# A six-phase fp32 transformer kernel: the first layer in couples of batches, and two expert products in f32r parts

### What does this kernel compute?

```python
    # x: (16, 512, 128) float32, T = 512 tokens per batch
    x = x + _layernorm(_L0_attn_ref(_layernorm(x, axis=-1), A, B, W, b), axis=-1)     # the first layer
    x = x + _layernorm(_L0_ffn_ref(_layernorm(x, axis=-1), ...), axis=-1)             # attention, then experts
    x = x + _layernorm(_L1_attn_ref(_layernorm(x, axis=-1), ...), axis=-1)            # spectral scan
    x = x + _layernorm(_L1_ffn_ref(_layernorm(x, axis=-1), ...), axis=-1)             # SwiGLU
    return x

    def _L0_attn_ref(x, A, B, W, b):
        u = jnp.einsum('bld,nd->bln', x, B)
        aa = jnp.broadcast_to(A, u.shape)
        def combine(c1, c2):
            a1, b1 = c1
            a2, b2 = c2
            return (a1 * a2, a2 * b1 + b2)
        _, h = jax.lax.associative_scan(combine, (aa, u), axis=1)
        return jnp.einsum('bln,on->blo', h, W) + b

    # in _L0_ffn_ref, per token, behind the attention: four experts, weighted by the two best gates
        o0 = _gelu(xf @ e0_up.T) @ e0_down.T
        o1 = jax.nn.silu(xf @ e1_w1.T) * (xf @ e1_w2.T) @ e1_down.T
        o2 = _gelu(_gelu(_gelu(xf @ e2_l1.T) @ e2_l2.T) @ e2_l3.T) @ e2_l4.T
        o3 = _gelu(_gelu(xf @ e3_down.T) @ e3_up.T) @ e3_out.T
        moe = wts[:, 0:1] * o0 + wts[:, 1:2] * o1 + wts[:, 2:3] * o2 + wts[:, 3:4] * o3
```

### What was edited?

In the first layer the pipeline over 16 batches, rolled in a loop, becomes an unrolled one over 8 couples of batches. VectorE no longer normalises x: ScalarE does, with scale and offset, into XL. The normalisation of y is one ScalarE pass instead of two. The bias product had one fp32 row of 512 columns; now it has three bf16 rows, which VectorE makes once from b (high, middle and low part). The outputs y have four banks instead of two. X is loaded couple by couple ahead of the constants, and half of the fill of K goes from GpSimd to ScalarE. In the expert layer e2b and e3b become three f32r products each. ScalarE evaluates the GELU of e2a, e3a and e2b twice, once to fp32 and once rounded to f32r, and VectorE subtracts chunk by chunk. VectorE's cast of G2 goes. The weights of e2b and e3b are split once at the start of the layer.

In the diff of the first layer the lines taken out are left out; they are the ones printed above.

```diff
...
+    minus_mean, ve, rstd, offset = (sb(f"s1_{x}", [P, 2, COUPLES, PER]) for x in ("minus_mean", "ve", "rstd", "offset"))
...
+    xT_bank, u_bank, y_bank = bank[0:2], bank[2:4], bank[4:8]
...
+            sp.dma_start(couple(X, 0), couple(x_dram, 0)).then_inc(x_in[0], 16)
+            sp.dma_start(ident, io["consts"][:, COLS["ident"][0]:COLS["ident"][1]]).then_inc(ident_in, 16)
+            sp.dma_start(BT[:, :], io["BT"][:, :]).then_inc(loaded, 16)
+            sp.dma_start(couple(X, 1), couple(x_dram, 1)).then_inc(x_in[1], 16)
+            sp.dma_start(b_rows[:, :], bcast_rows(io["b"], 3)).then_inc(b_in, 16)
+            sp.dma_start(Acol[:, :], column(io["A"])).then_inc(loaded, 16)
+            sp.dma_start(WT[:, :], io["WT"][:, :]).then_inc(loaded, 16)
+            for k in range(2, COUPLES):
+                sp.dma_start(couple(X, k), couple(x_dram, k)).then_inc(x_in[k], 16)
+            sp.dma_start(const[:, P:NCONST], io["consts"][:, P:NCONST]).then_inc(rest_in, 16)
             loads = list(weight_loads(w, io))
             for dst, src in loads:
                 sp.dma_start(dst, src).then_inc(weights_in, 16)
...
 
         @block.vector
         def _(dve):
...
+            def stats_of(sources, k, n):
+                for j, src in enumerate(sources):
+                    nc.vector.bn_stats(stats[:, j, :], src)
+                dve.drain()
+                for j in range(PER):
+                    nc.vector.bn_aggr(moments[:, n, PER * k + j, :], stats[:, j, :])
+                dve.drain()
+                return nc.vector.tensor_scalar(ve[:, n, k, :], moments[:, n, PER * k:PER * (k + 1), 1], LN_EPS, None, ALU.add)
+
+            def bias_parts():
+                dve.wait_ge(b_in, 16)
+                dve.wait_ge(ident_in, 16)
+                left = (b_rows[:, :], b_left[:, 0, :], b_left[:, 1, :])
+                for n in range(3):
+                    nc.vector.tensor_copy(b_parts[:, n, :], left[n])
+                    dve.drain()
+                    if n < 2:
+                        nc.vector.tensor_tensor(left[n + 1], left[n], b_parts[:, n, :], ALU.subtract)
+                        dve.drain()
+                for n in range(3):
+                    nc.vector.tensor_scalar(b_parts[:, n, :], b_parts[:, n, :], ident[0:3, n:n + 1], None, ALU.mult)
+                dve.drain()
+                nc.vector.tensor_tensor(b_parts[:, 3, :], b_parts[:, 0, :], b_parts[:, 1, :], ALU.add)
+                dve.drain()
+                nc.vector.tensor_tensor(b_parts[:, 3, :], b_parts[:, 3, :], b_parts[:, 2, :], ALU.add).then_inc(parts_ready, 1)
+
+            def x_stats(k):
+                dve.wait_ge(x_in[k], 16)
+                stats_of([X[:, PER * k + j, :] for j in range(PER)], k, 0).then_inc(var1, 1)
+
+            def scan(k):
+                for b in (2 * k, 2 * k + 1):
+                    dve.wait_ge(u_ready, b + 1)
+                    if b >= 4:
+                        dve.wait_ge(y_ready, b - 3)
+                    nc.vector.tensor_tensor_scan(h[:, b % 4, :], Acol[:, :].to_broadcast([P, T]), u_bank[b % 2][:, :], 0.0, ALU.mult,
+                                                 ALU.add).then_inc(h_ready, 1)
+
+            def y_stats(k):
+                dve.wait_ge(y_ready, 2 * k + 2)
+                stats_of([y_bank[(2 * k + j // NT) % 4][:, j % NT * D:(j % NT + 1) * D] for j in range(PER)], k, 1).then_inc(var2, 1)
+
+            nc.vector.memset(minus_half[:, :], -0.5)
+            nc.vector.memset(ones[:, :], 1.0).then_inc(filled, 1)
+            for step in range(COUPLES + 2):
+                if step == 2:
+                    dve.wait_ge(loaded, 48)
+                if step >= 2:
+                    scan(step - 2)
+                if step < COUPLES:
+                    x_stats(step)
+                if step == 1:
+                    bias_parts()
+                if step >= 2:
+                    y_stats(step - 2)
 
         @block.gpsimd
         def _(pool):
...
+            nc.gpsimd.memset(attn["K"][32:SHIFTED, :, :, :], 1.0)
+            pool.drain()
+            pool.wait_ge(filled, 1)
+
+            def invert(k, n):
+                nc.gpsimd.tensor_tensor(rstd[:, n, k, :], ve[:, n, k, :], minus_half[:, 0:PER], ALU.pow)
+                nc.gpsimd.tensor_scalar(minus_mean[:, n, k, :], moments[:, n, PER * k:PER * (k + 1), 0], -1.0, None, ALU.mult)
                 pool.drain()
...
+                return nc.gpsimd.tensor_tensor(offset[:, n, k, :], minus_mean[:, n, k, :], rstd[:, n, k, :], ALU.mult)
+
+            def invert_x(k):
+                pool.wait_ge(var1, k + 1)
+                invert(k, 0).then_inc(inverted1, 1)
+
+            def invert_y(k):
+                pool.wait_ge(var2, k + 1)
+                invert(k, 1).then_inc(inverted2, 1)
+
+            def add(k):
+                pool.wait_ge(z_ready, k + 1)
+                nc.gpsimd.tensor_tensor(couple(X, k), couple(X, k), couple(XL, k), ALU.add).then_inc(added, 1)
+
+            for step in range(COUPLES + 4):
+                if 3 <= step < COUPLES + 3:
+                    invert_y(step - 3)
+                if step >= 4:
+                    add(step - 4)
+                if step < COUPLES:
+                    invert_x(step)
 
         @block.scalar
         def _(act):
...
+            act.wait_ge(filled, 1)
+            for p in range(2):
+                nc.scalar.activation(attn["K"][96:64 + SHIFTED, p, :, :].rearrange("r a t -> r (a t)"),
+                                     minus_half[96:64 + SHIFTED, 0:1].to_broadcast([SHIFTED - 32, PAIRS * T]), ACT.Identity, scale=0.0, bias=1.0)
+
+            def normalise_x(k):
+                act.wait_ge(inverted1, k + 1)
+                for j in range(PER):
+                    last = nc.scalar.activation(XL[:, PER * k + j, :], X[:, PER * k + j, :], ACT.Identity, scale=rstd[:, 0, k, j:j + 1],
+                                                bias=offset[:, 0, k, j:j + 1])
+                last.then_inc(xl_ready, 1)
+
+            def copy_xT(b):
                 act.wait_ge(turned, b + 1)
...
+                if b >= 4:
+                    act.wait_ge(u_ready, b - 3)
+                nc.scalar.activation(xT[:, b % 4, :], xT_bank[b % 2][:, :], ACT.Copy).then_inc(xT_ready, 1)
+
+            def normalise_y(k):
+                act.wait_ge(inverted2, k + 1)
+                for j in range(PER):
+                    last = nc.scalar.activation(XL[:, PER * k + j, :], y_bank[(2 * k + j // NT) % 4][:, j % NT * D:(j % NT + 1) * D], ACT.Identity,
+                                                scale=rstd[:, 1, k, j:j + 1], bias=offset[:, 1, k, j:j + 1])
                 last.then_inc(z_ready, 1)
 
...
+            def attention_constants():
+                act.wait_ge(rest_in, 16)
+                for n, name in enumerate(("ident", "ident_swapped")):
+                    nc.scalar.activation(attn["identb"][:, n, :], const_part(const, name), ACT.Copy)
+                for n, name in enumerate(("mask", "mask_swapped")):
+                    nc.scalar.activation(attn["maskb"][:, n, :], const_part(const, name), ACT.Copy)
+
+            for step in range(1, COUPLES + 3):
+                if step <= COUPLES:
+                    normalise_x(step - 1)
+                    copy_xT(2 * step - 2), copy_xT(2 * step - 1)
+                if step == COUPLES:
+                    attention_constants()
+                if 3 <= step:
+                    normalise_y(step - 3)
 
         @block.tensor
         def _(pe):
...
+            pe.wait_ge(ident_in, 16)
+
+            def turn(k):
+                pe.wait_ge(xl_ready, k + 1)
+                for b in (2 * k, 2 * k + 1):
+                    if b >= 2:
+                        pe.wait_ge(xT_ready, b - 1)
+                    for t in range(NT):
+                        last = nc.tensor.transpose(xT_bank[b % 2][:, t * P:(t + 1) * P], XL[:, b * NT + t, :], ident)
+                    last.then_inc(turned, 1)
+
+            def project(k):
+                for b in (2 * k, 2 * k + 1):
+                    pe.wait_ge(xT_ready, b + 1)
+                    if b >= 2:
+                        pe.wait_ge(h_ready, b - 1)
+                    nc.tensor.matmul(u_bank[b % 2][:, :], BT[:, :], xT[:, b % 4, :], start=True, stop=True).then_inc(u_ready, 1)
+
+            def output(k):
+                if k >= 2:
+                    pe.wait_ge(z_ready, k - 1)
+                for b in (2 * k, 2 * k + 1):
+                    nc.tensor.matmul(y_bank[b % 4][:, :], ones[:, :], b_parts[:, 3, :].unsqueeze(1).to_broadcast([3, NT, D]),
+                                     start=True, stop=False)
+                    pe.wait_ge(h_ready, b + 1)
+                    for t in range(NT):
+                        last = nc.tensor.matmul(y_bank[b % 4][:, t * P:(t + 1) * P], h[:, b % 4, t * P:(t + 1) * P], WT[:, :],
+                                                start=False, stop=(t == NT - 1))
+                    last.then_inc(y_ready, 1)
+
```

(111 more changed lines are left out.)

7 lines of the change are left out of this document (removed).

### What does the profiler show before the change?

How to read it: one execution, slowest core, us unless ns; L and a number is a source line. 1 busy time by engine, 2 the same in 40 slices (tenths; PEclk the granted TensorE clock), 3 DMA queues, 4 the chain that set the end, 5 groups by cost and what they waited for, 6 DMA issues and landing times. The chain is left out here.

```text
span 1589.7 us, 35511 instructions
## 1 busy us (share of the span) xinstructions
PE 1294.8 (81%) x10424; PEld 794.8 (50%) x10424; DVE 1131.9 (71%) x3663; ACT 893.7 (56%) x1795; POOL 637.6 (40%) x849
## 2 busy tenths in 40 slices
PE   4885774699999999999988799999999575164996
PEld 1443332344444444444443678877887432044885
DVE  6766775777877787778772567776776668894773
ACT  2444776267777777777767344444444385055663
POOL 5546775233333333333333212222232360065665
PEclk8767998599999999999999899999999886556999
DMA  7000355012111111111110000000000000000011
GB/s 191 17 0 15 139 193 180 5 37 63 52 55 57 54 49 56 57 58 51 58 38 2 1 1 1 1 1 0 0 0 1 1 1 1 0 1 1 28 33 47
DMA packets 43503, 61.46 MB, mean 39 GB/s; under 512 B 6420, under 2 KB 31000, under 8 KB 43416
## 3 DMA queue, kind: packets, MB, share of 16 engines
q1 hardware_dynamic: 43416, 60.42, 11.8%
HBM read 38.12 MB, written 21.50 MB: 37 GB/s over the span
## 5 line engine op out<-in xcount | busy, mean ns | idle before, releaser
L946 DVE TENSOR_REDUCE a_neg<-bank 128x1 f32<-128x384 f32 (+3 forms) x768 | 421.5, 595 | 115.6 <-PE bank L830 112.7
L919 ACT ACTIVATE a_E<-bank 128x512 f32<-128x512 f32 (+2 forms) x768 | 362.9, 529 | 154.5 <-PE bank L815 147.3
L987 POOL TENSOR_SCALAR_AFFINE_SELECT a_E<-a_E 128x512 f32<-128x512 f32 x256 | 162.2, 634 | 304.1 <-ACT a_E L919 303.1
L822 PE MATMUL bank<-K,Q 48*128 48x128 bf16 (+3 forms) x1024 | 159.6, 311 | 56.3 <-DVE a_neg L946 38.1
L871 PE MATMUL bank<-a_E,V 128*9 128x512 f32 (+3 forms) x2048 | 186.6, 437 | 0.0
L815 PE MATMUL bank<-Q,K 51*128 51x512 bf16 (+3 forms) x1024 | 160.1, 307 | 17.5 <-ACT a_E L919 8.3
L830 PE MATMUL bank<-maskb,identb 64*128 64x128 bf16 x2048 | 141.6, 223 | 0.0
L815 PEld LDWEIGHTS bank<-Q,K 51*128 51x128 bf16 x1024 | 48.5, 93 | 185.8 <-ACT a_E L919 124.9
L830 PEld LDWEIGHTS bank<-maskb,identb 64*128 64x128 bf16 x2048 | 107.5, 99 | 36.7 <-issue 3.1
L1154 ACT ACTIVATE e_G<-bank 128x512 f32<-128x512 f32 x112 | 61.6, 595 | 100.8 <-PE bank L1110 55.4
L1125 PEld LDWEIGHTS bank<-down,e_H 128*128 128x128 f32 x768 | 93.2, 192 | 10.3 <-issue 7.7
(11 more groups left out here) (277 smaller groups left out, 2814.0 us busy)
## 6 DMA issues: line engine op xcount, KB each, us to landing
qk_parts<-q_parts SPq DMA_DIRECT2D x16, 768.0 KB, 5.2
Q<-qk_parts SPq DMA_DIRECT2D x64, 96.0 KB
K<-qk_parts SPq DMA_DIRECT2D x64, 96.0 KB
v_ones<-q_v SPq DMA_DIRECT2D x16, 288.0 KB, 6.1
V<-v_ones SPq DMA_DIRECT2D x16, 288.0 KB, 5.1
Q<-qk_parts SPq DMA_DIRECT2D x64, 64.0 KB
K<-qk_parts SPq DMA_DIRECT2D x64, 64.0 KB
out<-X SPq DMA_DIRECT2D x16, 256.0 KB, 2.3
```

What stands on the lines that cost most here:

```text
L822: return nc.tensor.matmul(bank_of_max(("max", g, 2 * k + x, 0))[:, at:at + wide], Q[rows, mp, h // 2, qt * P:(qt + 1) * P], K[rows, mp, h ...
L919: nc.scalar.activation(E[g % 2][kt][:, heads[0]:heads[-1] + 1:2, :], bank_of_score(("score", g, 2 * k + x, 0))[:, 0:len(heads) * wide].rea ...
L946: nc.vector.tensor_reduce(out=neg[:, 1 - p, qt, x, pair:pair + nh], in_=bank_of_max(("max", g, 2 * k + x, 0))[:, 0:nh * wide].rearrange("p ...
L987: nc.gpsimd.affine_select(out=E[g % 2][kt][:, :, 0:P], in_=E[g % 2][kt][:, :, 0:P], compare_op=ALU.is_ge, fill=0.0, base=0, pattern=[[0, G ...
```

### How fast was the old version?

| what | before |
|---|---|
| three timed runs, us | 1590.46, 1595.04, 1596.71 (median 1595.04) |
| the profiled execution's own time, us | 1592.59 |
| its span, us | 1589.7 |
| busy share of the span | TensorE 81%, VectorE 71%, ScalarE 56%, GpSimd 40% |
| first layer: first statistics of X, last addition to X ends, us from the start | 14.96, 131.46 |
| qkv layer's first statistics, us | 132.00 |
| expert layer: TensorE starts e2b of three successive batches, us | 899.27, 922.01 and, twelve batches on, 1194.79 |
| one batch there: the last matmul of e2a runs until, ScalarE's GELU of it (2 x 595 ns on 128x512) runs, VectorE frees from the gate weights, TensorE starts e2b, us | 1192.47, 1192.51 to 1193.59, 1193.25, 1194.79 |
| clock granted to TensorE, mean of the span | 0.899 of full speed |

### What was expected?

The first layer was taken as bound by the engine-to-engine chain, the expert layer by TensorE at full clock. From 1595 us, minus 35 (first layer), minus 10 (experts), plus 2 (weight splitting) gave 1552, shaded to 1551; range 1536 to 1568.

### Did it help?

Run time went down by 3.4%.

The changed kernel takes 1539.39 us (median, 1537.95 to 1542.5) against 1592.88 us of the kernel before in the same runs: a ratio of 0.9656, interval [0.9632, 0.9679], 53.5 us less.

| stretch, bounded by | before, us | after, us | difference |
|---|---|---|---|
| start to the qkv layer's first statistics | 132.0 | 89.7 | -42.3 |
| from there to the experts' first scaled tile | 749.4 | 748.4 | -1.0 |
| from there to the spectral layer's first memset | 379.6 | 371.8 | -7.8 |
| from there to the end | 328.7 | 328.6 | -0.1 |

The account below looks back on a forecast made before the run.

Parts of the forecast that it names:

- 44 us as shaded: Whole kernel: the summed time of 1552 us was shaded to a predicted 1551 us.
- one term, the first layer: First layer: predicted to end near 96 us instead of 131.5, a gain of 35 us.
- the sum had 8 us: Expert layer and its start: 10 us gained over 16 batches, less 2 us for splitting weights.
- I take 9 us: First layer: time per couple, as TensorE at half clock takes about as long as VectorE; eight couples 72 us.
- VectorE's part, put at 8.5 us: First layer: VectorE's work per couple, 2.4 + 3.6 + 1.6 + about 0.9 us, other engines hidden behind it.
- about 0.9: First layer: VectorE's remaining work per couple beside scans, statistics and aggregates, in us.
- The filling of 17 us: First layer: the start, with X's first couple loaded first, and filling the pipeline take 17 us.
- The drain, put at 7 us: First layer: emptying the pipeline after the eight couples takes 7 us.
- 0.8 us per batch: Expert layer: TensorE's saving from shorter products, one from 3.60 to 3.04 us, the other from 1.91 to 1.65.
- a wait of 0.2 us ahead of e2b: Expert layer: new TensorE wait per batch, because ScalarE's second GELU pass lengthens its work from 1.1 to 2.2 us.
- Splitting two more weights: Start of the expert layer: splitting on GpSimd delays its first inversion by about 1.5 us, 2 in the sum.
- The way to the other side: Expert layer: new waits cost TensorE its full clock; at 0.8 the kernel takes about 1645 us; slower given 0.03.

Follow-up runs that it names:

- e3b: Not a run: a TensorE product in the expert layer, 1.91 us in the kernel before, which the change turns into three f32r products.

### Why the prediction held, and what it missed

The prediction was 1551 us, range 1536 to 1568; measured 1539.4. Its direction and the place of the gain were right. The gain of 53.5 us is larger than the forecast, 43 us as summed and 44 us as shaded, and nearly all of the difference lies in one term, the first layer: 42.3 us of the span's 51.2 instead of 35. For the experts and their start the sum had 8 us, and the stretch fell by 7.8.

- **Main cause.** The gain comes from the first layer: its end moves from 132.0 to 89.7 us, 42.3 of the span's 51.2 us. With the changed first layer alone the span fell by 44.7 us (1546.9 us timed, a ratio of 0.968); with the changed experts alone it fell by 6.0 us (1586.7 us timed, a ratio of 0.993). In the first layer two batches took 12.95 us on average before and 7.9 us after. Before, a batch took 5.8 us where VectorE's own sequence was the limit and 7.1 us at half clock, where TensorE and the scan were. The change shortens both: VectorE's sequence for two batches fell from 11.6 to 7.25 us, and TensorE was busy for 49 us instead of 83.
- **Which part of it.** The parts need each other. Put back on VectorE, the normalisation of x costs 18 us in this layer (timed 1566.8 us, ratio to before 0.981 instead of 0.966), 8 to 10 of them, by an estimate, because GpSimd's addition then overlaps it. With the bias product back to one fp32 row the layer is 17 us longer (1558.9 us, ratio 0.976). And x moved to ScalarE in the old kernel alone gained nothing (ratio 1.0024 [1.0001, 1.0047]), though that run has waits of its own for GpSimd's offset. VectorE needs 7.25 us per couple and the loop through TensorE and ScalarE 7.67 us at full clock, so lengthening either lengthens the step. What the couples, the single pass over y and the four banks are worth by themselves was not run. For the couples the traces give an estimate: VectorE's sequence for two batches fell by 4.4 us, and the normalisation (2 x 1.11 us) is 2.2 of that; the other 2.2 us are shorter pauses and eight instructions in a row where there were four.
- **The first layer's step: "I take 9 us" per couple.** This term was mis-sized: it took 7.9 us on average. VectorE's part, put at 8.5 us, was 7.25 us; the largest part of that is the "about 0.9" for little else, which took 0.34 us. TensorE was counted at half clock, and the granted clock of the stretch rose from 0.69 to 0.92. Whether the clock rose because the step grew shorter or helped to shorten it, no run separates; but in a run of the changed first layer with the clock at 1.00 to 74 us it was only 1.7 us shorter. The prediction had VectorE set the step, with the other engines hidden behind it. That held for the first two of seven steps (7.29 and 7.36 us). In the others the step was a loop that the prediction did not have: the outputs beside ScalarE's normalisation of x, then transposes, copies and the normalisation of y, 7.67 us at full clock. The layer ended at 89 us, not at 96.
- **Start and drain.** The filling of 17 us was right: the first scan starts at 17.64 us, and at 23.61 us before; X's first couple now comes ahead of the constants. These 6 us are part of the 42. The drain, put at 7 us, was about 8: eight steps of 7.9 us end at 80.9 us, and the last addition at 89.1.
- **Experts, the products.** 0.8 us per batch was foreseen. The undisturbed period fell by 1.0 us, from 22.73 to 21.7. An fp32 product of 128x512 took 0.86 us (3.43 us for four) and its three f32r parts 0.69 us (2.78 us for four). The Trainium skill, "FP8 and Floating Point Precision", TensorE Precision Notes, counts four passes for true FP32; if each part is one pass, three instead of four would be a factor of 0.75, an estimate from that count. The traces show 0.81.
- **Experts, the wait.** I placed a wait of 0.2 us ahead of e2b, for ScalarE's second pass over the GELU. It did not appear there. The waits were at e2c, 11 of them of 0.15 to 0.39 us, and their cause was another: VectorE's subtraction for e2b ran beside GpSimd's addition of z to X. They made the mean period 22.2 us, 0.5 us more than the undisturbed one. With the addition cut to one element per tile the waits vanished and the stretch of the experts fell by 8.8 us, from 371.8 to 363.0; by the period 0.5 x 16 = 8 us of that were to be expected.
- **Experts, the start.** Splitting two more weights was put at 1.5 us, 2 in the sum. GpSimd's first inversion started 3.03 us behind the layer's first statistics instead of 1.89, so 1.1 us later.
- **The way to the other side.** TensorE in the expert layer did not lose its clock: with waits of up to 0.4 us in most batches it was granted 1.00 from 860 to 1190 us.

### What carries over to other kernels?

When two loops have almost the same length, the change that relieves one of them can show nothing by itself; undo one part at a time from the fast end to see what it is worth there (here 18 and 17 us, where one part alone in the old kernel gained nothing). A product that only adds a bias costs its full time if it stands in the loop between the engines, whatever the engine's mean busy share says: give it the cheapest form (here three bf16 rows that add up to the value, 0.31 us instead of 1.05). And look at what an engine's result starts on its neighbours: here VectorE starts the addition on GpSimd that slows VectorE's own next instruction, which is on TensorE's path.

### What did the runs show of the hardware?

- A VectorE subtraction with both inputs in on-chip memory and a GpSimd addition that reads it hold each other up: 2.40 us for two subtractions beside the addition instead of 1.30 without it, and 1.80 us for that addition instead of the 1.27 us that it takes in the kernel before. The Trainium skill, "SBUF — State Buffer", section "Who interferes with whom", says that such a VectorE instruction contends with a GpSimd instruction that reads SBUF; the traces agree.
- VectorE's normalisation of a couple (eight scale-and-subtract instructions) went from 2.1 to 4.1 us when GpSimd's addition ran beside it. The Trainium skill, "SBUF — State Buffer", section "Who interferes with whom", counts tensor_scalar among the instructions that can take the shared pair of ports; that agrees with this trace.
- The busy share of TensorE said little of its clock, since busy time stretches as the clock falls: the same bias product and outputs took 2.05 us in one batch and 3.87 us in another at 0.50. The share was 82% of the first layer before at a granted 0.69, 80% after at 0.92, and 85% of a step with the fp32 bias product at 0.83.
